# Recommendation tower: pairs in 12 slots with repeated feature rows, layers over merged and narrow tiles, twelve looked-up tables

## The diff under test

The pairs go into 12 slots in place of 14, so `prod` has three blocks of 128 rows, not four. For that `feat` has 32 columns a sample: the 27 features and five of them a second time (`twice`, four copies by VectorE); the stationary side of a sample's product is 32 wide, the moving side 27. A unit is picked by three VectorE operations in place of two. Tables 10 and 11 are looked up for samples 256 to 511 as well, in place of gathers: 68 gathers, not 72. The layers run on samples 0:128, 128:256, 256:448 and 448:512 (four passes, not five); in the last pass the weights of layers 1 and 2 are loaded 32 columns at a time into a column group of the array each. The load of table 2 waits until table 0 is rounded, and the loads of weights and small arrays come one table later. The three orders are written anew.

```diff
-LOOKED_LATE = [0, 1, 4, 7]
+LOOKED_LATE = [0, 1, 4, 7, 10, 11]
 TILES = [128, 128, 128, 64, 64]
+LAYERED = [(0,), (1,), (2, 3), (4,)]
+SLOTS = 12
+EXTRA, EXTRA_AT = 3, 0
+TWICE = range(1, 1 + ROWS - 1 - len(PLACES))
+FEATURE_OF_ROW = [*range(len(PLACES) + 1), *TWICE]
+def columns_of(slot):
+    extra = slot - EXTRA_AT
+    return [2 * slot, 2 * slot + 1] + ([2 * SLOTS + extra] if 0 <= extra < EXTRA else [])
...
+    NARROW = True
+    PICKS = 3
...
     PE_ORDER = [
-        ("ids", 0), ("look", 0), ("turn", 0, 0), ("ids", 1), ("turn", 0, 1), ("ids", 2), ("look", 1),
...
+        ("ids", 0), ("ids", 1), ("look", 0), ("ids", 2), ("look", 1), ("turn", 0, 0), ("ids", 3),
+        ("turn", 0, 1), ("look", 2), ("turn", 0, 2), ("ids", 4), ("dense", 0, 0), ("dense", 0, 1),
...
+        ("gram", 2), ("ids", 11), ("look", 10), ("dense", 1, 1), ("turn", 2, 0), ("turn", 2, 1), ("gram", 3),
+        ("turn", 2, 2), ("turn", 2, 3), ("look", 11), ("turn", 3, 0), ("layer1", 1, 0), ("gram", 4),
+        ("layer1", 1, 1), ("turn", 3, 1), ("gram", 5), ("dense", 2, 0), ("gram", 6), ("dense", 2, 1),
+        ("turn", 4, 0), ("layer2", 1), ("turn", 4, 1), ("layer1", 2, 0), ("turn", 4, 2), ("layer1", 2, 1),
+        ("layer3", 1), ("dense", 3, 0), ("gram", 7), ("dense", 3, 1), ("layer2", 2), ("layer1", 3, 0),
+        ("layer1", 3, 1), ("layer3", 2), ("layer2", 3), ("layer3", 3),
     ]
...
     DVE_ORDER = [
...
+        ("low", 9), ("onehot", 10, 0), ("onehot", 10, 1), ("low", 10), ("onehot", 11, 0), ("low", 11),
+        ("pick", 2), ("onehot", 11, 1), ("pick", 3), ("spread", 1), ("pick", 4), ("pick", 5), ("spread", 2),
+        ("pick", 6), ("spread", 3), ("pick", 7), ("spread", 4),
     ]
...
-        feat = sb("feat", [P, B, C])
-        picked = sb("picked", [P, 2, SLOTS, max(QS)])
+        feat = sb("feat", [P, B, ROWS])
+        picked = sb("picked", [P, PICKS, SLOTS, max(QS)])
...
             for e in range(NLOOK):
                 if e >= TABS:
                     sp.wait_ge(low_ready, e - TABS + 1)
+                elif e == 2:
+                    sp.wait_ge(high_ready, 1)
                 sp.dma_start(tab[:, e % TABS, 0:CH[e]], looked[e]).then_inc(tab_in[e], 16)
...
+            def column_groups(w):
+                width = ROWS if NARROW and w == LAST_LAYERED else P
+                return [slice(c, c + width) for c in range(0, P, width)]
+            def position(columns):
+                return {} if columns == slice(0, P) else {"tile_position": (0, columns.start)}
...
+                    pe.wait_ge(twice_ready, START[t] // P + 1)
...
-                        last = nc.tensor.matmul(gram[j * ROWS:j * ROWS + C, n % GBANKS, q * C:(q + 1) * C],
-                                                sample, sample, start=True, stop=True,
+                        last = nc.tensor.matmul(gram[j * ROWS:(j + 1) * ROWS, unit % GBANKS, q * C:(q + 1) * C],
+                                                feat[:, sample, :], feat[:, sample, 0:C], start=True, stop=True,
                                                 tile_position=(0, j * ROWS))
...
                     for k in range(KT):
-                        last = nc.tensor.matmul(h1_tile(t, m), wp[:, k, m * P:(m + 1) * P],
-                                                prod[:, k, tile_samples(t)],
-                                                start=False, stop=(k == KT - 1), skip_group_check=True)
+                        for columns in column_groups(w):
+                            weights = wp[:, k, m * P + columns.start:m * P + columns.stop]
+                            last = nc.tensor.matmul(h1_part(w, m)[columns, :], weights, prod[:, k, SAMPLES[w]],
+                                                    start=False, stop=(k == KT - 1), skip_group_check=True,
+                                                    **position(columns))
...
-                nc.vector.tensor_copy(to, unit[:, SLOTS - 1:C, :]).then_inc(second_picked, 1)
-                dve.wait_ge(second_picked, n + 1)
-                nc.vector.copy_predicated(to[:, 0:SLOTS - 1, :], mask, unit[:, 0:SLOTS - 1, :]
-                                          ).then_inc(unit_picked, 1)
+            def copy_twice(part):
+                samples = slice(part * P, (part + 1) * P)
+                dve.wait_ge(feat_ready, max(pass_nr["look", e] for e in range(NLOOK) if e + 1 in TWICE) + 1)
+                nc.vector.tensor_copy(feat[:, samples, C:ROWS], feat[:, samples, TWICE.start:TWICE.stop]
+                                      ).then_inc(twice_ready, 1)
...
+                nc.vector.tensor_copy(to, products[:, 1:2 * SLOTS:2, :]).then_inc(odd_picked, 1)
+                dve.wait_ge(odd_picked, unit + 1)
+                nc.vector.copy_predicated(to, mask[:, 0:SLOTS], products[:, 0:2 * SLOTS:2, :]).then_inc(even_picked, 1)
+                dve.wait_ge(even_picked, unit + 1)
+                nc.vector.copy_predicated(to[:, EXTRA_AT:EXTRA_AT + EXTRA], mask[:, SLOTS:],
+                                          products[:, 2 * SLOTS:C, :]).then_inc(unit_picked, 1)
```

More of the change, by code:

```diff
@@ L22, with cells_of_pairs, find @@
 TILES = [128, 128, 128, 64, 64]
-def slots_of(places):
-    half = places // 2
-    return half + 1, [range(c + 1, c + 1 + half) for c in range(half)]
+LAYERED = [(0,), (1,), (2, 3), (4,)]
[6 more added lines that the diff above has]
+    return [2 * slot, 2 * slot + 1] + ([2 * SLOTS + extra] if 0 <= extra < EXTRA else [])
+def cells_of_pairs(places):
+    slot_of = {c: s for s in range(SLOTS) for c in columns_of(s)}
+    rows_of = [[r for r in range(ROWS) if FEATURE_OF_ROW[r] == f] for f in range(places)]
+    owner = {}
+    def find(pair, seen):
+        for a, b in (pair, pair[::-1]):
+            for r in rows_of[a]:
+                cell = r, slot_of[b]
+                if cell in seen:
+                    continue
+                seen.add(cell)
+                if cell not in owner or find(owner[cell][0], seen):
+                    owner[cell] = pair, b
+                    return True
+        return False
+    for a in range(places):
+        for b in range(a + 1, places):
+            assert find((a, b), set())
+    return {pair: (r, s, column) for (r, s), (pair, column) in owner.items()}
 def gathers_of(t):
@@ L55, in interaction_tower @@
     START = [sum(TILES[:t]) for t in range(NT)]
+    NLAYERED = len(LAYERED)
+    LAST_LAYERED = NLAYERED - 1
+    SAMPLES = [slice(START[tiles[0]], START[tiles[-1]] + TILES[tiles[-1]]) for tiles in LAYERED]
+    WIDTH = [samples.stop - samples.start for samples in SAMPLES]
     FROM = [0 if e < len(LOOKED) else LATE for e in range(NLOOK)]
@@ L77, in interaction_tower @@
     UNIT0 = [sum(UNITS[:t]) for t in range(NT)]
+    UNIT_OF = [(t, u) for t in range(NT) for u in range(UNITS[t])]
     GBANKS = 2
+    NARROW = True
+    PICKS = 3
     TBANKS = 2
@@ L105, in interaction_tower @@
-        ("turn", 4, 1), ("turn", 4, 2), ("layer1", 3, 1), ("gram", 4, 0), ("layer3", 2), ("dense", 4, 0),
-        ("dense", 4, 1), ("layer2", 3), ("layer1", 4, 0), ("layer1", 4, 1), ("layer3", 3), ("layer2", 4),
-        ("layer3", 4),
+        ("ids", 0), ("ids", 1), ("look", 0), ("ids", 2), ("look", 1), ("turn", 0, 0), ("ids", 3),
+        ("turn", 0, 1), ("look", 2), ("turn", 0, 2), ("ids", 4), ("dense", 0, 0), ("dense", 0, 1),
+        ("turn", 0, 3), ("look", 3), ("turn", 0, 4), ("ids", 5), ("look", 4), ("turn", 1, 0), ("turn", 1, 1),
@@ new lines, in interaction_tower @@
+        ("ids", 6), ("look", 5), ("ids", 7), ("turn", 1, 2), ("gram", 0), ("gram", 1), ("look", 6),
+        ("turn", 1, 3), ("layer1", 0, 0), ("ids", 8), ("look", 7), ("turn", 1, 4), ("dense", 1, 0),
+        ("layer1", 0, 1), ("ids", 9), ("look", 8), ("layer2", 0), ("ids", 10), ("look", 9), ("layer3", 0),
+        ("gram", 2), ("ids", 11), ("look", 10), ("dense", 1, 1), ("turn", 2, 0), ("turn", 2, 1), ("gram", 3),
+        ("turn", 2, 2), ("turn", 2, 3), ("look", 11), ("turn", 3, 0), ("layer1", 1, 0), ("gram", 4),
@@ new lines, in interaction_tower @@
+        ("turned", 0, 3), ("looked", 3), ("turned", 0, 4), ("high", 5), ("looked", 4), ("turned", 1, 0),
+        ("high", 6), ("turned", 1, 1), ("looked", 5), ("high", 7), ("turned", 1, 2), ("spread", 0),
+        ("looked", 6), ("turned", 1, 3), ("high", 8), ("relu1", 0, 0), ("looked", 7), ("turned", 1, 4),
+        ("high", 9), ("relu1", 0, 1), ("looked", 8), ("high", 10), ("relu2", 0), ("looked", 9), ("y", 0),
+        ("high", 11), ("looked", 10), ("turned", 2, 0), ("turned", 2, 1), ("turned", 2, 2), ("turned", 2, 3),
@@ L121, in interaction_tower @@
+        ("spread", 1), ("looked", 11), ("turned", 3, 0), ("relu1", 1, 0), ("relu1", 1, 1), ("turned", 3, 1),
+        ("spread", 2), ("spread", 3), ("turned", 4, 0), ("turned", 4, 1), ("relu2", 1), ("turned", 4, 2),
+        ("relu1", 2, 0), ("relu1", 2, 1), ("y", 1), ("spread", 4), ("relu2", 2), ("relu1", 3, 0),
+        ("relu1", 3, 1), ("y", 2), ("relu2", 3), ("y", 3),
     ]
     DVE_ORDER = [
```

(110 more changed lines are left out.)

108 lines of the change are left out of this document (48 added, 60 removed), and 4 rows, old and new, of the table ACT_ORDER.

## The computation

```python
# x: (512, 128), ids: (512, 26), 26 tables of 1000 to 125000 rows x 128
e = stack([tbl_f[ids[:, f]] for f in range(26)], axis=1)      # 512 x 26 x 128
sd = einsum('bfd,bd->bf', e, x)
ss = einsum('bfd,bgd->bfg', e, e)
pairs = ss[:, iu, ju]                                         # upper triangle without diagonal, 325
h = concatenate([x, sd, pairs, x], axis=1)                    # 512 x 607
h = maximum(h @ W_top1 + b_top1, 0)                           # 607 -> 512
h = maximum(h @ W_top2 + b_top2, 0)                           # 512 -> 256
y = h @ W_top3                                                # 256 -> 1
```

## Where the time went without the edit

| | |
|---|---|
| time, median of 3 runs | 123.01 us (122.65 to 124.81) |
| profiled execution, its own time | 124.16 us |
| its span | 122.4 us |
| TensorE busy | 98.9 us (81%), 1582 instructions |
| VectorE busy | 71.8 us (59%) |
| ScalarE busy | 63.3 us (52%) |
| GpSimd busy | 70.6 us (58%), 72 gathers |
| share of the chain that ended last | PE 67%, issue 8%, ACT 7%, DMA 7%, POOL 6%, DVE 5% |
| TensorE busy, 60 to 90 us | 28.2 of 30 us |
| TensorE busy, 100 to 116 us | 16.0 of 16 us |
| VectorE busy, 0 to 70 us | 58.7 of 70 us |
| VectorE busy, 80 us to the end | 8.5 of 42.4 us |

### One profiled run, no edit

The page is one execution under the profiler, slowest core; times in us unless marked ns, Lnnn a source line. Parts: engine busy times, 40 slices in busy tenths (PEclk is TensorE's granted clock), DMA queues, the critical chain, the costliest instruction groups (busy, mean ns, idle before and its releaser), DMA issues.

```text
span 122.4 us, 3625 instructions
## 1 busy us (share of the span) xinstructions
PE 98.9 (81%) x1582; PEld 86.2 (70%) x1582; DVE 71.8 (59%) x128; ACT 63.3 (52%) x116; POOL 70.6 (58%) x80
## 2 busy tenths in 40 slices
PE   0259609989957979749999995999968799999993
PEld 0036408858835858639999974999945699999981
DVE  3899499999798979846697932620026205107000
ACT  6530573093667064904786663484501964866331
POOL 2787787877877878777787787878777000000000
PEclk9999995999998699996899999999997699999999
DMA  3895999711691823722121212212122100000000
GB/s 95 299 386 170 272 325 365 263 50 51 206 320 47 272 54 59 264 63 58 43 70 43 62 47 50 70 48 58 50 56 56 27 0 5 0 5 5 0 0 1
DMA packets 5681, 13.20 MB, mean 108 GB/s; under 512 B 2305, under 2 KB 2305, under 8 KB 5666
## 3 DMA queue, kind: packets, MB, share of 16 engines
q1 hardware_dynamic: 3314, 8.19, 19.7%
q0 software_dynamic: 2304, 4.72, 14.3%
q10 hardware_dynamic: 48, 0.07, 0.2%
HBM read 12.97 MB, written 0.00 MB: 106 GB/s over the span
## 4 chain that ended last, share of the span: by engine, by line
PE 67%; issue 8%; ACT 7%; DMA 7%; POOL 6%; DVE 5%
PE turned L353 23%; PE h1p L391 14%; PE gram L370 10%; PE h2p L406 7%; POOL rows L316 6%; DMA rows<-in_tbl,ids_sb 5%; PE turned L340 4%; DVE onehot L536 4%; PE h1p L382 3%; ACT feat L471 3%; DMA ids_sb<-in_ids 2%; ACT prod L285 2%; PE h2p L414 2%; PE idp L332 1%; DVE low L544 1%
## 5 line engine op out<-in xcount | busy, mean ns | idle before, releaser
L316 POOL DMA_INDIRECT rows<-in_tbl,ids_sb x56 | 54.7, 976 | 18.7 <-issue 16.5
L536 DVE TENSOR_TENSOR onehot<-idp,rownr 128x2048 fp32r<-128x2048 f32 (+1 forms) x20 | 38.5, 1963 | 4.9 <-PE idp L332 3.0
L353 PE MATMUL turned<-onehot,high 128*128 128x512 f32 (+1 forms) x88 | 23.2, 417 | 4.4 <-ACT high L458 3.0
L464 ACT COPY feat<-turned 128x512 f32<-128x512 f32 (+2 forms) x19 | 21.7, 1166 | 3.9 <-PE turned L340 3.9
L353 PEld LDWEIGHTS turned<-onehot,high 128*128 128x128 f32 x88 | 17.1, 234 | 8.4 <-issue 3.5
L471 ACT COPY feat<-turned 128x512 f32<-128x512 f32 (+1 forms) x10 | 9.8, 978 | 23.9 <-PE turned L353 23.9
L556 DVE COPY picked<-gram 128x224 f32<-128x224 f32 x8 | 3.1, 391 | 31.8 <-PE gram L370 31.8
L391 PE MATMUL h1p<-prod,wp 128*128 128x128 f32 (+1 forms) x152 | 18.0, 275 | 0.8 <-ACT prod L285 0.8
L391 PEld LDWEIGHTS h1p<-prod,wp 128*128 128x128 f32 x152 | 17.4, 192 | 1.2 <-ACT prod L285 1.2
L353 PE MATMUL turned<-onehot,low 128*128 128x512 f32 (+1 forms) x88 | 18.3, 354 | 0.0
L316 POOL DMA_INDIRECT rows<-in_all_gathered,ids_sb x16 | 15.1, 944 | 4.9 <-issue 4.9
(11 more groups left out here) (35 smaller groups left out, 51.6 us busy)
## 6 DMA issues: line engine op xcount, KB each, us to landing
tab<-in_parts SPq DMA_DIRECT2D x6, 512.0 KB, 5.0
tab<-in_parts SPq DMA_DIRECT2D x4, 640.0 KB, 3.8
wp<-in_w_pairs SPq DMA_DIRECT2D x4, 256.0 KB, 4.9
rows<-in_tbl,ids_sb POOLq DMA_INDIRECT x56, 2.7
wd<-in_w_dense SPq DMA_DIRECT2D x1, 512.0 KB, 7.7
w2s<-in_w SPq DMA_DIRECT2D x1, 512.0 KB, 7.1
xT<-in_x_T SPq DMA_DIRECT2D x1, 256.0 KB, 6.5
rows<-in_all_gathered,ids_sb POOLq DMA_INDIRECT x16, 2.5
```

Source lines behind the costliest of these rows:

```text
L316: pool.indirect_dma_start(out=rows[:, HALF[t], SLOT0[t] + i, :], out_offset=None, in_=table, in_offset=bass.IndirectOffsetOnAxis(ap=ids_sb ...
L353: last = nc.tensor.matmul(turned[:, n % TBANKS, looked_samples(e)], part[:, e % 2, c, :], onehot[:, e % 2, c, looked_samples(e)], start=(p ...
L464: nc.scalar.copy(feat[:, tile_samples(t), f0:f1].rearrange("p s f -> p f s"), turned[:, n % TBANKS, 0:len(group) * P].rearrange("p (f s) - ...
L536: nc.vector.tensor_tensor(onehot[:, e % 2, piece, samples], of_samples, of_rows, ALU.is_equal).then_inc(onehot_ready, 1)
```

## Timing with the edit

New time over old: 0.936, so faster.

| | before | after |
|---|---|---|
| median | 124.22 us (10 runs, 122.65 to 125.61) | 115.68 us (10 runs, 114.54 to 117.09) |
| ratio, 95% interval | | 0.936 (0.930 to 0.941) |
| span of the profiled execution | 122.4 us | 114.1 us |
| mean granted clock of TensorE | 0.944 | 0.985 |
| TensorE busy | 98.9 us | 92.9 us |

The kernel became faster by 8.5 us of the median; the forecast was 116.4 us (112.5 to 121.0). Executions of one kernel scatter by some 2 us here, so for the experiments the range of the runs stands beside the median.

The account below looks back on a forecast made before the run. VectorE was taken to bound the kernel up to 70 us, then TensorE. The last look at 82 us plus 33.8 us after it gave a 115.8 us span; 0.6 us more made a 116.4 us median, range 112.5 to 121.0.

Parts of the forecast that it names:

- TensorE bounds the kernel from 70 us on: Whole kernel: VectorE's one-hots and remainders set the pace up to 70 us, TensorE from there.
- a layer instruction is paid by itself and not by samples up to 128: Layers: a full-width instruction takes about 0.12 us whether 128 or 64 samples move.
- The merged pass: Samples 256 to 447: 24 layer-1 instructions for 64 save about 3.5 us; layers 2, 3 and dense part about 1.8.
- The narrow pass: Last pass: 48 instructions split into 160 narrow ones at 0.023 us, 3.7 us for 5.6 us, 1.9 saved.
- The wider gram: Gram instructions: the 32-wide gram may cost up to 0.7 us more.
- What remains behind the last look: End of TensorE's queue: 41.6 us after the last look shrink to about 33.8 us.
- the transposes behind the last look: After the last look: transposes of four fewer gathers give 0.4 us.
- the three blocks for samples 128 to 255: Layers on samples 128 to 255: three blocks in place of four save 0.9 us.
- The start: Before the last look: filled idle time, earlier identifiers and fewer VectorE gaps take back 6 us; last look at 82 us.
- gathers bind nothing: Gathers of rows: they end some 5 us earlier and set no limit.
- the two tables are a cost: Before the last look: two more looks add 2.7 us each on TensorE, 9.3 us together on VectorE.

## Review

### Why the prediction was right

**Main cause.** The kernel became faster because the three layers, which stand alone in TensorE's queue once the tables are looked up, became shorter. With five full-width passes over four blocks of rows put back, and all else of the change kept, the kernel took 124.9 us (124.5 to 125.4), against 115.7 us with the change and 124.2 us before it: all of the gain and a little more was gone. In the traces 30.6 us follow the last look (the last product of a table with its one-hot) in the changed kernel, 38.8 us with the layers put back, and 41.6 us followed it before. Put back one at a time, the fourth block of rows, the separate passes and the full-width loads cost 3.2, 3.5 and 1.3 us by their medians, about 8 of the 9.2 us that they cost together, though runs of the first two lie 3 us apart.

**That TensorE bounds the kernel from 70 us on, and that a layer instruction is paid by itself and not by samples up to 128** held. After 70 us TensorE idles only 3.1 us in the changed kernel, up to its last instruction. 32 instructions on 64 samples took 3.6 us in the kernel with the layers put back, as 32 on 128 samples did before. The Trainium skill's page "TensorE: Matmul & The Clock Gate", section "LDWEIGHTS (loading the stationary operand)", says that a weight load takes P / 1.2 ns for P columns; for 128 columns that makes an estimate of 107 ns, and the trace has 0.11 to 0.12 us from one instruction to the next, so it agrees, although 0.19 us is recorded for each load, one overlapping the next. For the 32-column loads the same formula makes an estimate of 27 ns; there the trace differs, with 0.11 us recorded for each load and 0.010 to 0.014 us from one to the next, and the trace decides.

**The merged pass** was bounded at 0.12 to 0.18 us per instruction on 192 samples; it takes 0.172, near the upper end. Layer 1 on samples 256 to 447 went from 7.4 to 4.1 us, 3.3 saved for the 3.5 booked. With those samples split into two passes again, 3.0 us more stood behind the last look, and the median was 119.2 us (116.5 to 119.6, so between 0.8 and 3.5 us for this part).

**The narrow pass was priced too high.** The prediction scaled the gram's 0.010 us by samples to 0.023 us, and so had 3.7 us for layers 1 and 2 of the last pass in place of 5.6. The trace shows 0.014 us in layer 1, which took 1.36 us, and 1.73 us for layer 2 with 0.35 us of standstill in it: 3.1 us, so 2.5 saved and not 1.9. Of that the narrow loads alone gave 1.6 in the trace (with full-width loads put back layer 1 took 2.77 us and layer 2 1.93), where the prediction's prices give 1.1, 40 instructions of 0.12 us against 3.7 us. The kernel with full-width loads was 1.3 us slower (117.0 us, 116.6 to 118.0); a gap elsewhere in the instruction stream was 0.56 us shorter in its trace, which covers the difference to 1.6. The Trainium skill's page "TensorEngine Tiling (Array Packing)", section "Tiling Modes", says that tiles may execute weight loads and matmuls in parallel; the 0.014 us from one instruction to the next, against a single narrow load's length of 0.11 us in the trace, agrees.

**The wider gram** was booked with up to 0.7 us; it cost nothing (1.29 us a unit against 1.27).

**What remains behind the last look** was forecast as 33.8 us and is 30.6. Of the 3.2 us, 0.6 is the narrow pass and 0.7 the gram. Most of the rest was not in the sum. Before, the transposes behind the last look took 3.7 us, eight of them at a lowered clock (0.66 from 92 to 96 us) behind a gap of 1.32 us:

```profile
94.23 1.97 PE L340 MATMUL turned<-ident,rows 128*128 128x128 f32 x8
```

Now they take 1.6 us: there are 14 and not 24, mostly because the new order puts all of those for samples 256 to 383 ahead of the last look, and all run at full clock. For that 0.4 us was booked. A wait of 0.80 us for ScalarE's copies into `prod` is gone as well. Against these, the merged pass and the three blocks for samples 128 to 255 gave 0.4 us less than booked.

**The start** was forecast to give back 6 of about 11 us of added VectorE work, with the last look at 82 us; it came at 83.5. VectorE's tables ended at 78.9 us, inside the forecast 77 to 80 but 7.4 us later than before, so about 4 us were given back and not 6. The reason given, that two looks fill TensorE's 4 us of idle time at the first gathers, is half of it: that wait is gone, but the wait before the first look grew from 3.00 to 4.66 us, and the first two looks take as long as before, 10.1 against 10.4 us, since the slow instructions moved from the second look to the first. Up to the first pairs (the first products of a sample's features) TensorE idles 12.6 us in place of 15.2, and they start 3.4 us earlier. The clock gave its share later: at 38 us a look took 5.4 us at a granted clock of 0.59 behind 2.35 us of idle time, and the same look takes 3.6 us at 35.5 us now. With the old orders and loads up to the first pairs put back the idle time and the lowered clock returned (4.6 us, then 0.64), the first pairs came 3.8 us later, and the median was 118.8 us (116.6 to 119.5).

**The step that failed: gathers bind nothing, and the two tables are a cost.** With ten looked-up tables the changed kernel took 115.4 us (115.1 to 116.6), the same as with twelve. TensorE then waits 4.07 us for the rows of samples 384 to 447, and the window from 80 to 84 us shows a clock of 0.69; together that is as much as the two looks had taken. With ten tables the last gather starts at 93.8 us, as it did before the change (with twelve at 89.6), but the last transposes of gathered rows moved from 106.9 us to between 97.2 and 99.5. So the prediction compared the gathers only with their state before; once the work in front of them shrinks and is ordered anew, they are the next limit. In the changed kernel itself TensorE waits for them twice before the first pairs, 1.06 and 0.44 us. Whether ten tables would be faster in an order that fills the 4.07 us isn't shown.

**The number was in part luck.** The span was forecast as 115.8 us and is 114.1: the last look came 1.5 us later than forecast and 3.2 us less followed it. The forecast then added 0.6 us to come from the span to the median, from a profiled run of the kernel before that was itself 1.2 us above the median of its three runs; in the changed kernel the median lies 1.6 us above the span. So errors of +1.5, -3.2 and +1.0 us make the -0.7 us between the forecast 116.4 and the measured 115.7.

### What to carry to other kernels

Where an engine's queue is dense up to the end, count its instructions by their start-to-start price in that stretch: merging two small passes and leaving out a quarter of a contraction paid here wherever nothing else set the pace, while the first pass, beside VectorE's tables, hid most of its share. When work in front of a stream of transfers shrinks, price the transfers against the new schedule, not the old one; extra work that fills the wait for them can be free. And look behind each gap on TensorE for a second cost, the lowered clock: it followed gaps of 1.32 to 4.59 us here, though not those of 1.3 to 1.5 us that stand near 94 us in the changed kernel and in four of its variants. A wait that is filled in one place should be looked for in another, as here before the first look.

### What the runs showed that was not expected

- Narrow weight loads on four column groups: 96 instructions of 32 columns and 64 samples in 1.36 us, 0.014 us each, with a weight load lasting 0.11 us; four of them do the work of one full-width instruction of 0.12 us in half its time.
- A gap with no releaser stood at the same instruction of the gram stream, after some 198 instructions, in every kernel: 1.64 us before, 2.97 us after, 2.6 to 3.5 us in the experiments, with the clock lowered behind it in each. Its cause isn't shown; it was longer in the kernels whose second gram unit came while a load of a table was under way, but no run varied that alone.
- Three kernels (old start, fourth block, two passes) had runs about 3 us apart with no change in the program; parts of the gain smaller than that are given only as ranges.
